# Gate products of the second FFN on unscaled int4 weights, with the group scales applied by ScalarE and the four parts added by GpSimd

## The chip, the cores and the metric

One core of a Trainium2 chip runs the whole program. The metric is the device time of one execution, in microseconds (us). The kernel before was timed three times: 2678.79 us in the median, 2674.79 to 2678.91. The profiled execution took 2678.64 us.

## What is computed

Two layers follow each other on 2 sequences of 512 tokens with 512 features, in float32. Each layer is a mixer (Mamba-2, then an attention), and beside it an FFN whose output gates it: x = x + mixer(xn) * silu(FFN(xn)). The change touches the FFN of the second layer alone. Its weights are int4 numbers with one scale for each output row and each group of 128 inputs:

```python
W[o, i] = q[o, i] * s[o, i // 128]            # q in -8..7
gate_score   = silu(einsum('bsh,ih->bsi', x, Wg))      # 512 -> 1792
intermediate = gate_score * einsum('bsh,ih->bsi', x, Wu)
out          = einsum('bsi,hi->bsh', intermediate, Wd) # 1792 -> 512
```

A group of 128 inputs is just one inner step of a 128x128 matmul tile, and a row of outputs lies on one partition of the result.

## The kernel before

The program is written engine by engine in raw instructions. Each engine has a list of work in a fixed order, and semaphores tie the lists together; nothing is scheduled by a tool. Two batches follow each other (b = 0 and b = 1, the two sequences), each as Mamba, first FFN, attention, second FFN.

**Exact products.** A matmul takes float32 operands that are rounded to fewer bits ("fp32r"). So each operand is kept as a high part (rounded by ScalarE, `w_hi`, `xh`, `hh`) and a low part (the rest, `w_lo` by GpSimd, `xl` and `hl` by VectorE). A product in three passes is hi\*xl + lo\*xh + hi\*xh (`split3`, L358 to L360). Weights that are small whole numbers have no low part, and two passes do (L1527, L1528). Engines are PE (TensorE), ACT (ScalarE), DVE (VectorE), POOL (GpSimd) and SP (SyncE, which issues the loads).

**Second FFN.** The 1792 hidden rows go in 14 stages f of 128. In stage f PE makes the gate product of f (4 inner steps k), the up product of f (4 inner steps), and then the down product of stage f-1 (4 output tiles, one step each). Gate and up tiles are int4 with group scales: DVE multiplies the raw tile by a tile of scales (`scale_tile`, L1640, into `w_f`), ACT rounds it to `w_hi` (`make_hi`, L535), POOL takes the rest (`make_lo`, L542), and PE uses three passes: 24 matmuls of 512 columns for gate and up. The down tiles stay unscaled: two passes, 8 matmuls, each output tile in a PSUM bank of its own, and DVE multiplies by the scale while it adds the bank to `fx` (`add_down`, L1654 and L1657). That makes 32 matmuls a stage.

**Elementwise work of a stage.** ACT: Silu of the gate bank to `gs` (L1597), the high part `hh` of the hidden rows (L1605), three `make_hi`. DVE: two `scale_tile`, four steps of `add_down` for stage f-2, then `hf` = up bank \* `gs` (L1672), then `hl` = `hf` - `hh` (L1675). POOL: two `make_lo`. The banks `FG`, `FG`+1 and `FU`, `FU`+1 alternate between even and odd stages for gate and up, so that PE's stage f waits for `hf` of f-2 alone. `down` waits for `hl` of its stage and, bank by bank, for the `add_down` of the stage before (semaphore `down_acc`).

**Rings.** Weight tiles come by SP into 6 raw buffers (`RAW`), and `w_hi`, `w_lo`, `w_f` have 3 (`RING`). Scale tiles of 256 KB come from memory in a ring of `QRING` = 4.

**Around it.** Ahead of the second FFN PE makes the attention's output product (8 tiles); ACT copies its last bank to `s2` (L2102, shown as `s<-ps`) and in batch 0 loads another table for a square root. After the second FFN of batch 0 the Mamba of batch 1 follows, after that of batch 1 the residual sum and the stores.

Of the kernel before, what the change touches and what calls it, by code (L numbers as in the profile page):

```python
# [52 lines left out]
QRING = 4  # L53
# [12 lines left out]
N_SCALED = 2 * MF  # L66
# [19 lines left out]
def place_memory(nc, ctx, A):  # L86
# [71 lines left out]
    with ExitStack() as scope:  # L158
# [34 lines left out]
        with ExitStack() as inner:  # L193
# [8 lines left out]
            m.w_f = sb("w_f", [P, RING, 512], scope=inner)  # L202
            m.q_scale = sb("q_scale", [P, QRING, 512], scope=inner)
            m.sq = sb("sq", [P, KX, T], scope=inner)
    with ExitStack() as scope:
# [14 lines left out]
def place_semaphores(nc, ctx):  # L220
# [47 lines left out]
    s.fx_loaded = sem("fx_loaded")  # L268
    s.ff_gs = sem("ff_gs")
# [253 lines left out]
def make_hi(act, m, s, at, n):  # L523
# [976 lines left out]
class Stage:  # L1500


    def __init__(self, eng, b, kind, i=0):
# [4 lines left out]
        self.d = number(eng, b * MF * KX)  # L1508
        self.i = i
# [21 lines left out]

def ffn_in(pe, m, s, at, kind, f, which):
# [3 lines left out]
    for k in range(KX):  # L1536
        mm = ffn_times(pe, m, kind, n, m.ps[:, (FG, FU)[which] + f % 2, :], k, m.xh[:, k, :], m.xl[:, k, :],
# [4 lines left out]
def ffn_pe(pe, m, s, b, kind):  # L1542
# [17 lines left out]

    def stage(o, f, _):
        n = o.base + first_tile(f)
        if f >= 2:
            pe.wait_ge(s.ff_h, o.h + (f - 1))
        elif kind == 0 and f == 1:
            pe.wait_ge(s.sd_ready, (b + 1) * NJ + 1)
        elif kind == 1:
# [13 lines left out]
def ffn_act(act, m, s, b, kind):  # L1581
# [3 lines left out]

    def stage(o, f, col):
# [3 lines left out]
        if kind == 0 and f < 2:  # L1590
# [10 lines left out]
        act.wait_ge(s.ff_h, o.h + (f + 1))
        if f >= 2:

            act.wait_ge(s.w_used, o.at.tiles + (n + RING))
        act.activation(m.hh[:, f % 2, :], m.hf[:, f % 2, :], ACT.Copy).then_inc(s.ff_hh, 1)  # L1605
# [3 lines left out]
    o = run_stages(act, b, kind, stage)  # L1609
# [23 lines left out]
def scale_tile(dve, m, s, at, n):  # L1633
# [10 lines left out]
def ffn_dve(dve, m, s, b, kind):  # L1644
# [15 lines left out]
    def stage(o, f, col):  # L1660
        n = o.base + first_tile(f)
        if kind == 1:
            for k in range(2 if f == 0 else 3):
                if n + RING + k < o.base + N_FFN and not down_tile(n + RING + k):
                    scale_tile(dve, m, s, o.at, n + RING + k)
# [6 lines left out]
        dve.scalar_tensor_tensor(m.hf[:, f % 2, :], m.ps[:, FU + f % 2, :], column(m.fs, MF + col) if kind == 0 else 1.0,  # L1672
# [30 lines left out]
def ffn_pool(pool, m, s, b):  # L1703

    kind = 1
    start = Stage(pool, b, kind)
    for k in range(RING):
        make_lo(pool, m, s, start.at, start.base + k)

    def stage(o, f, _):  # L1710
        n = o.base + first_tile(f)
        for k in range(2 if f == 0 else 3):
            if n + RING + k < o.base + N_FFN and not down_tile(n + RING + k):
                make_lo(pool, m, s, o.at, n + RING + k)

    run_stages(pool, b, kind, stage)
# [392 lines left out]
def att_dve(dve, m, s, b):  # L2109
# [187 lines left out]
    for k in range(RING):  # L2297
        scale_tile(dve, m, s, at, BASE_FFN1 + k)
# [340 lines left out]
```

## Time and profile before

| | us |
|---|---|
| median of 3 runs | 2678.79 |
| profiled execution | 2678.64 |
| its span, first to last instruction | 2676.8 |
| PE busy | 2558.8 (96%) |
| DVE busy | 2064.7 (77%) |
| ACT busy | 1482.9 (55%) |
| POOL busy | 1529.9 (57%) |
| second FFN of batch 0, first gate product to `hf` of the last stage | 1254.14 to 1353.01 |
| the same of batch 1 | 2562.97 to 2661.74 |

The page's first part gives for each engine the time in which it had an instruction under way. Matmuls overlap: one of 512 columns shows 0.39 us, but the next starts 0.23 us after it, so the pace of PE is read from start to start. In the timeline each row gives the start, the duration, the engine, the line, the operation with output and inputs, the shape and how many like instructions are merged (x1, x2); in brackets stands the idle time ahead of it and what ended it. ACT and DVE overlap neighbours too, by some 0.1 us.

### The profile page before, as it was taken

What the parts mean: (1) busy time and instruction counts of PE and PEld (TensorE: products, weight loads), DVE (VectorE), ACT (ScalarE), POOL (GpSimd) and SP (SyncE); (2) the same over time, 40 slices, a digit from 0 to 9 for tenths busy, and PEclk for the clock granted to TensorE, in tenths of its full rate; (3) what the DMA queues carried; (4) which work ended last, traced back from release to release, by engine and by line L of the source; (5) the groups of instructions that cost most, each with busy time, mean ns of one, the idle gap of its engine ahead of it and who ended that gap; (6) DMA issues with size and microseconds to landing.
All of it is one profiled execution on the core that took longest, in us unless ns stands there. A gap on an engine that the chain in (4) does not pass through costs nothing.

```text
span 2676.8 us, 43698 instructions
## 1 busy us (share of the span) xinstructions
PE 2558.8 (96%) x15718; PEld 2075.7 (78%) x15718; DVE 2064.7 (77%) x3174; ACT 1482.9 (55%) x3046; POOL 1529.9 (57%) x1098
## 2 busy tenths in 40 slices
PE   6899999999999979999989999999999998999998
PEld 4788888888887758967867888888888876798686
DVE  4899999999996357454788999999999943664547
ACT  5555565556555445475465555555565555545843
POOL 5566666666664456853355666666666620486532
PEclk9999999999999989999999999999999999999999
DMA  5444444444444754512634444444444433354053
GB/s 171 142 149 145 153 154 154 143 141 154 152 154 132 234 165 128 164 52 68 184 95 141 152 148 154 149 158 140 143 154 154 148 107 106 98 154 130 1 153 118
DMA packets 175893, 371.07 MB, mean 139 GB/s; under 512 B 21056, under 2 KB 22848, under 8 KB 175168
## 3 DMA queue, kind: packets, MB, share of 16 engines
q1 hardware_dynamic: 168768, 357.64, 42.1%
q10 hardware_dynamic: 6912, 10.64, 1.2%
q8 instruction: 127, 2.08, 0.3%
q14 instruction: 86, 0.70, 0.1%
HBM read 356.80 MB, written 11.40 MB: 138 GB/s over the span
## 4 chain that ended last, share of the span: by engine, by line
PE 80%; DVE 11%; ACT 3%; issue 2%; DMA 2%; POOL 0%; SPq 0%; ACTq 0%; DVEq 0%; POOLq 0%
PE ps L358 13%; PE ps L360 13%; PE ps L359 13%; PE ps L1115 4%; PE ps L1137 4%; PE ps L1139 4%; PE ps L1138 4%; PE ps L1527 3%; PE ps L1528 3%; PE ps L1103 3%; PE ps L1120 3%; PE ps L1091 2%; DVE ps L1315 2%; PE ps L1907 2%; DVE s_tok L1369 2%
## 5 line engine op out<-in xcount | busy, mean ns | idle before, releaser
L542 POOL TENSOR_TENSOR w_lo<-raw,w_hi 128x512 fp32r<-128x512 f32 x612 | 904.9, 1490 | 398.2 <-ACT w_hi L535 389.9
L535 ACT ACTIVATE w_hi<-raw 128x512 fp32r<-128x512 f32 (+1 forms) x724 | 452.9, 628 | 435.7 <-PE ps L1139 188.1
L358 PE MATMUL ps<-xl,w_hi 128*128 128x512 f32 x1472 | 598.0, 406 | 15.0 <-DVE xl L619 6.6
L360 PE MATMUL ps<-xh,w_hi 128*128 128x512 f32 x1472 | 578.0, 393 | 0.0
L359 PE MATMUL ps<-xh,w_lo 128*128 128x512 f32 x1472 | 576.3, 392 | 0.0
L1315 DVE TENSOR_TENSOR_SCAN ps<-eL,ident 128x512 f32<-128x512 f32 x256 | 459.0, 1793 | 0.5
L1224 ACT ACTIVATE Xd<-Xk,to_end 128x64 f32<-128x64 f32 x768 | 222.0, 338 | 354.9 <-DVE Xk L1307 354.9
L1427 POOL TENSOR_TENSOR yacc<-yacc,ysq 128x512 f32<-128x512 f32 x112 | 145.1, 1296 | 432.4 <-ACT ysq L1243 432.4
L358 PEld LDWEIGHTS ps<-xl,w_hi 128*128 128x128 f32 x1472 | 278.5, 189 | 78.5 <-issue 10.7
L360 PEld LDWEIGHTS ps<-xh,w_hi 128*128 128x128 f32 x1472 | 277.7, 189 | 61.6
L359 PEld LDWEIGHTS ps<-xh,w_lo 128*128 128x128 f32 x1472 | 279.1, 190 | 56.8 <-issue 3.4
L1339 DVE SCALAR_TENSOR_TENSOR hs<-ps,jp,hs 128x509 f32<-128x509 f32 (+2 forms) x384 | 286.0, 745 | 40.6 <-ACT hs L1202 32.8
L1418 POOL TENSOR_TENSOR Ce<-CT,eC 128x768 f32<-128x768 f32 x128 | 236.8, 1850 | 0.0
L1137 PE MATMUL ps<-w_hi,yl 128*128 128x512 f32 x512 | 215.3, 420 | 2.3 <-DVE yl L1329 2.3
L1139 PE MATMUL ps<-w_hi,yh 128*128 128x512 f32 x512 | 202.3, 395 | 0.0
L1138 PE MATMUL ps<-w_lo,yh 128*128 128x512 f32 x512 | 202.0, 395 | 0.0
L1115 PE MATMUL ps<-Mm,Xk 128*64 128x128 f32 x2048 | 185.3, 280 | 9.0 <-DVE Ss L1352 9.0
L1323 DVE TENSOR_TENSOR Mm<-ps,GT 128x512 f32<-128x512 f32 x256 | 175.7, 686 | 4.4
L1115 PEld LDWEIGHTS ps<-Mm,Xk 128*64 128x64 f32 x2048 | 119.9, 137 | 55.8 <-issue 55.8
L1120 PE MATMUL ps<-Ce,Ss 128*64 128x128 f32 x1536 | 151.3, 274 | 0.0
L542 POOL TENSOR_TENSOR w_lo<-w_f,w_hi 128x512 fp32r<-128x512 f32 x56 | 72.3, 1292 | 127.0 <-ACT w_hi L535 127.0
L1352 DVE SCALAR_TENSOR_TENSOR Ss<-Ss,eC,ps 128x64 f32<-128x64 f32 x512 | 121.0, 278 | 18.2 <-DVE Ss L1346 0.5
(255 smaller groups left out, 5099.5 us busy)
## 6 DMA issues: line engine op xcount, KB each, us to landing
raw<-in_wf SPq DMA_DIRECT2D x548, 256.0 KB, 4.2
eL<-step_decay SPq DMA_DIRECT2D x128, 512.0 KB, 4.2
eC<-chunk_decay SPq DMA_DIRECT2D x128, 384.0 KB, 4.5
raw<-in_wi SPq DMA_DIRECT2D x168, 256.0 KB, 2.7
raw<-mixed SPq DMA_DIRECT2D x64, 256.0 KB, 2.7
q_scale<-in_q_scales SPq DMA_DIRECT2D x56, 256.0 KB, 3.5
taps_late<-in_wf SPq DMA_DIRECT2D x18, 256.0 KB, 3.6
taps_first<-in_wf SPq DMA_DIRECT2D x18, 256.0 KB, 3.6
```

What stands on the lines that cost most here:

```text
L358: pe.matmul(out, hi, xlo, start=first, stop=False)
L359: pe.matmul(out, lo, xhi, start=False, stop=False)
L360: return pe.matmul(out, hi, xhi, start=False, stop=last)
L535: act.activation(m.w_hi[:, n % RING, :], src, ACT.Copy).then_inc(s.hi_ready, 1)
L542: pool.tensor_tensor(m.w_lo[:, n % RING, :], src, m.w_hi[:, n % RING, :].bitcast(F32), ALU.subtract).then_inc(s.lo_ready, 1)
L1115: mm = pe.matmul(out, m.Xk[:, c, r, :], m.Mm[:, k % 2, r, c * P:(c + 1) * P], start=True, stop=c == 0)
L1137: pe.matmul(out, m.yl[:, k % 2, cols], hi, start=t == 0, stop=False)
L1138: pe.matmul(out, m.yh[:, k % 2, cols], lo, start=False, stop=False)
L1139: mm = pe.matmul(out, m.yh[:, k % 2, cols], hi, start=False, stop=t == NT - 1)
L1315: dve.tensor_tensor_scan(m.ps[:, LB, :], m.eL[:, k % 2, r * T:(r + 1) * T], m.ident4[:, :], 0.0, ALU.mult, ALU.add).then_inc(s.scanned, 1)
L1339: dve.scalar_tensor_tensor(m.hs[:, k % 2, 3 - tap:T], m.ps[:, HB, 0:T - (3 - tap)], tile_param(m, o, tap, k), m.hs[:, k % 2, 3 - tap:T], A ...
L1418: pool.tensor_tensor(m.Ce[:, k % 2, :, :], m.CT[:, k % NT, P:T].unsqueeze(1).to_broadcast([P, 2, LATER]), m.eC[:, k % 4, :, :], ALU.mult). ...
```

## The change

Only the gate tiles of the second FFN change their way. They are no longer scaled by DVE: ACT turns the raw int4 tile into `w_hi` directly, there is no `w_lo`, and PE uses two passes. Since each inner step has a scale of its own, each goes to a PSUM bank of its own; three banks take turns (`gate_bank`: `FG`, `FG`+1, `FU`+1), and the up product has the one bank `FU`. ACT copies each bank to SBUF with the scale of its rows (`parts`, four a stage); POOL adds the four in three additions, the last into `gs`; ACT takes the Silu in place. ACT's `hh` of stage f-1 now stands behind the first copy of stage f. Up tiles are scaled and split as before. Scale tiles halve (`QRING` = 2, `N_SCALED` = 14), and the gate's scales come once a batch in one small load (`gate_s`, 128x56).

```diff
-QRING = 4
+QRING = 2
-N_SCALED = 2 * MF
+N_SCALED = MF
...
+def gate_bank(f, k):
+    return (FG, FG + 1, FU + 1)[(KX * f + k) % 3]
...
+    def gate_groups(o, f):
+        n = gate_tile(1, f)
+        tile_split(pe, s, o.at, n)
+        for k in range(KX):
+            q = KX * f + k
+            if q == 0:
+                pe.wait_ge(s.s2_copied, b * KX + 3)
+            elif q == 1:
+                pe.wait_ge(s.s2_copied, b * KX + KX)
+                if b + 1 < NB:
+                    pe.wait_ge(s.ln_sd, (b + 1) * 2 + 1)
+            elif q >= 3:
+                pe.wait_ge(s.gate_part, o.p * KX + (q - 2))
+            mm = ffn_times(pe, m, 0, n, m.ps[:, gate_bank(f, k), :], k, m.xh[:, k, :], m.xl[:, k, :], True, True)
+            if k < KX - 1:
+                mm.then_inc(s.gate_mm, 1)
+        mm.then_inc(s.w_used, 1)
...
+        if kind == 1:
+            gate_groups(o, f)
+            if f:
+                pe.wait_ge(s.ff_h, o.h + f)
+            ffn_in(pe, m, s, o.at, 1, f, 1)
...
+    def stage1(o, f, _):
+        n = o.base + first_tile(f)
+        if f == 0:
+            act.wait_ge(s.gate_s_loaded, (b + 1) * 16)
+        for k in range(KX):
+            if k < KX - 1:
+                act.wait_ge(s.gate_mm, o.p * (KX - 1) + ((KX - 1) * f + k + 1))
+            else:
+                act.wait_ge(s.w_used, o.at.tiles + (gate_tile(1, f) + 1 + RING))
+            act.activation(m.parts[:, k, :], m.ps[:, gate_bank(f, k), :], ACT.Copy,
+                           scale=column(m.gate_s, KX * f + k)).then_inc(s.gate_part, 1)
+            if k == 0 and f:
+                hidden_high(o, f - 1)
+        for k in (RING,) if f == 0 else range(2, 5):
+            if first_tile(f) + k < N_FFN:
+                make_hi(act, m, s, o.at, n + k)
+        act.wait_ge(s.gate_sum, o.p * 3 + (3 * f + 3))
+        act.activation(m.gs[:, f % 2, :], m.gs[:, f % 2, :], ACT.Silu).then_inc(s.ff_gs, 1)
...
     def stage(o, f, col):
         n = o.base + first_tile(f)
         if kind == 1:
-            for k in range(2 if f == 0 else 3):
-                if n + RING + k < o.base + N_FFN and not down_tile(n + RING + k):
-                    scale_tile(dve, m, s, o.at, n + RING + k)
+            if f + 1 < MF:
+                scale_tile(dve, m, s, o.at, up_tile(1, f + 1))
...
+        a, c = m.parts, m.gs[:, f % 2, :]
+        pool.wait_ge(s.gate_part, o.p * KX + (KX * f + 2))
+        pool.tensor_tensor(a[:, 1, :], a[:, 0, :], a[:, 1, :], ALU.add).then_inc(s.gate_sum, 1)
+        pool.wait_ge(s.gate_part, o.p * KX + (KX * f + 4))
+        pool.tensor_tensor(a[:, 3, :], a[:, 2, :], a[:, 3, :], ALU.add).then_inc(s.gate_sum, 1)
+        if f >= 2:
+            pool.wait_ge(s.ff_h, o.h + (f - 1))
+        pool.wait_ge(s.gate_sum, o.p * 3 + (3 * f + 2))
+        pool.tensor_tensor(c, a[:, 1, :], a[:, 3, :], ALU.add).then_inc(s.gate_sum, 1)
+        if f + 1 < MF:
+            make_lo(pool, m, s, o.at, up_tile(1, f + 1))
```

How ACT's list reads in one stage of the second FFN, before (`w_hi<-w_f` are gate and up tiles, `w_hi<-raw` is a down tile):

```order
L1605 ACTIVATE hh<-hf 128x512 [waits w_used,ff_h]
L535 ACTIVATE w_hi<-raw 128x512 [waits w_loaded4,w_used]
L535 ACTIVATE w_hi<-w_f 128x512 [waits w_scaled,w_used]
L1597 ACTIVATE gs<-ps 128x512 [waits ff_h,w_used]
L535 ACTIVATE w_hi<-w_f 128x512 [waits w_scaled,w_used]
```

and now (the first row is part 0 of the stage; `w_hi<-raw` are the down and the next gate tile):

```order
L1640 ACTIVATE parts<-ps,gate_s 128x512 [waits gate_mm]
L1628 ACTIVATE hh<-hf 128x512 [waits w_used,ff_h]
L1640 ACTIVATE parts<-ps,gate_s 128x512 [waits gate_mm] x2
L1640 ACTIVATE parts<-ps,gate_s 128x512 [waits w_used]
L546 ACTIVATE w_hi<-raw 128x512 [waits w_loaded4,w_used]
L546 ACTIVATE w_hi<-raw 128x512 [waits w_loaded5,w_used]
L546 ACTIVATE w_hi<-w_f 128x512 [waits w_scaled,w_used]
L1648 ACTIVATE gs<-gs 128x512 [waits gate_sum]
```

The Silu moved from the middle of the stage to its end, behind POOL's sum, and `hh` of the stage before moved in between the first two copies of the stage.

DVE's list from one `hl` to the next, before:

```order
L1675 TENSOR_TENSOR hl<-hf,hh 128x512 [waits ff_hh]
L1640 TENSOR_TENSOR w_f<-raw,q_scale 128x512 [waits lo_ready,q_loaded0,w_loaded5]
L1640 TENSOR_TENSOR w_f<-raw,q_scale 128x512 [waits lo_ready,q_loaded1,w_loaded0]
L1657 SCALAR_TENSOR_TENSOR fx<-ps,fs,fx 128x512 [waits down_acc,down_mm] x3
L1657 SCALAR_TENSOR_TENSOR fx<-ps,fs,fx 128x512 [waits down_acc,w_used]
L1672 SCALAR_TENSOR_TENSOR hf<-ps,gs 128x512 [waits ff_hh,w_used,ff_gs]
```

and now:

```order
L1736 TENSOR_TENSOR hl<-hf,hh 128x512 [waits ff_hh]
L1702 TENSOR_TENSOR w_f<-raw,q_scale 128x512 [waits lo_ready,q_loaded0,w_loaded0]
L1719 SCALAR_TENSOR_TENSOR fx<-ps,fs,fx 128x512 [waits down_acc,down_mm] x3
L1719 SCALAR_TENSOR_TENSOR fx<-ps,fs,fx 128x512 [waits down_acc,w_used]
L1733 SCALAR_TENSOR_TENSOR hf<-ps,gs 128x512 [waits ff_hh,w_used,ff_gs]
```

One scaling fell away; the one of the next up tile still stands between `hl` and the additions.

POOL's list in the second FFN was 28 `make_lo` in a row. Now a stage reads:

```order
L1772 TENSOR_TENSOR parts<-parts 128x512 [waits gate_part]
L1774 TENSOR_TENSOR parts<-parts 128x512 [waits gate_part]
L1778 TENSOR_TENSOR gs<-parts 128x512 [waits gate_sum,ff_h]
L553 TENSOR_TENSOR w_lo<-w_f,w_hi 128x512 [waits hi_ready]
```

Three additions of tiles in SBUF came in ahead of one `make_lo`.

## Rows read from the trace of the kernel before

**Rows 1.** The page's first part: engine, busy us (share), instructions.
```profile
PE 2558.8 (96%) x15718; PEld 2075.7 (78%) x15718; DVE 2064.7 (77%) x3174; ACT 1482.9 (55%) x3046; POOL 1529.9 (57%) x1098
```
**Rows 2.** Timeline of PE, from one gate product to the next.
```profile
1281.60 0.39 PE L358 MATMUL ps<-xl,w_hi 128*128 128x512 f32 x1
...
1287.05 0.40 PE L1527 MATMUL ps<-hl,w_hi 128*128 128x512 f32 x1
...
1288.90 0.39 PE L358 MATMUL ps<-xl,w_hi 128*128 128x512 f32 x1
```
**Rows 3.** Timeline of ACT in the same stage.
```profile
1284.53 0.63 ACT L535 ACTIVATE w_hi<-w_f 128x512 fp32r<-128x512 f32 x1 [2.10 <-PE ps L360]
1285.07 0.58 ACT L1597 ACTIVATE gs<-ps 128x512 f32<-128x512 f32 x1
...
1288.04 0.64 ACT L1605 ACTIVATE hh<-hf 128x512 fp32r<-128x512 f32 x1 [0.15 <-DVE hf L1672]
```
**Rows 4.** Timeline of DVE behind that hh.
```profile
1288.71 1.09 DVE L1675 TENSOR_TENSOR hl<-hf,hh 128x512 fp32r<-128x512 f32 x1 [0.70 <-ACT hh L1605]
1289.72 1.28 DVE L1640 TENSOR_TENSOR w_f<-raw,q_scale 128x512 f32<-128x512 int32 x2
1290.92 2.71 DVE L1657 SCALAR_TENSOR_TENSOR fx<-ps,fs,fx 128x512 f32<-128x512 f32 x4
```
**Rows 5.** Timeline of POOL in the same stage.
```profile
1285.24 1.29 POOL L542 TENSOR_TENSOR w_lo<-w_f,w_hi 128x512 fp32r<-128x512 f32 x1 [3.29 <-ACT w_hi L535]
1287.96 1.29 POOL L542 TENSOR_TENSOR w_lo<-w_f,w_hi 128x512 fp32r<-128x512 f32 x1 [1.43 <-ACT w_hi L535]
```
**Rows 6.** Instructions of L1597 (durations min/median/max in ns, first and last start).
```profile
L1597 ACT ACTIVATE gs<-ps,fs x28: 667/672/682, 852.6 to 2249.1; 128x512 f32<-128x512 f32 x28
```
**Rows 7.** Timeline of DVE, stage 0 of batch 0, with POOL idle.
```profile
1263.37 0.69 DVE L1675 TENSOR_TENSOR hl<-hf,hh 128x512 fp32r<-128x512 f32 x1 [0.70 <-ACT hh L1605]
1263.97 1.28 DVE L1640 TENSOR_TENSOR w_f<-raw,q_scale 128x512 f32<-128x512 int32 x2
```
**Rows 8.** Timeline of DVE, then of POOL, in the attention of batch 0.
```profile
1078.52 0.68 DVE L2178 TENSOR_TENSOR xn<-xn,rstd 128x512 f32<-128x512 f32 x1
1079.12 1.76 DVE L2208 TENSOR_TENSOR ta<-qb_qsq,cos 128x512 f32<-128x512 f32 x1
...
1078.56 1.77 POOL L542 TENSOR_TENSOR w_lo<-raw,w_hi 128x512 fp32r<-128x512 f32 x1
```
**Rows 9.** Timeline of POOL: additions that wait for the one before.
```profile
959.57 1.26 POOL L481 TENSOR_TENSOR taps_first<-taps_first 128x512 f32<-128x512 f32 x1
960.91 1.26 POOL L484 TENSOR_TENSOR taps_first<-taps_first 128x512 f32<-128x512 f32 x1
```
**Rows 10.** Timelines at batch 1's start and end: ACT, then DVE.
```profile
2563.71 0.58 ACT L2102 ACTIVATE s<-ps 128x512 f32<-128x512 f32 x1
...
2568.69 0.69 DVE L1672 SCALAR_TENSOR_TENSOR hf<-ps,gs 128x512 f32<-128x512 f32 x1 [8.30 <-PE ps L360]
...
2661.74 0.69 DVE L1672 SCALAR_TENSOR_TENSOR hf<-ps,gs 128x512 f32<-128x512 f32 x1 [2.18 <-issue]
```
**Rows 11.** The same of batch 0: DVE, ACT, DVE.
```profile
1258.63 0.68 DVE L1640 TENSOR_TENSOR w_f<-raw,q_scale 128x512 f32<-128x512 int32 x1
...
1260.05 1.28 ACT L1597 ACT_TABLE_LOAD   x1
...
1261.98 0.69 DVE L1672 SCALAR_TENSOR_TENSOR hf<-ps,gs 128x512 f32<-128x512 f32 x1 [2.67 <-ACT gs L1597]
...
1353.01 0.69 DVE L1672 SCALAR_TENSOR_TENSOR hf<-ps,gs 128x512 f32<-128x512 f32 x1 [2.18 <-issue]
```
**Rows 12.** Timelines of batch 0's last down product: DVE, then PE.
```profile
1355.01 2.72 DVE L1657 SCALAR_TENSOR_TENSOR fx<-ps,fs,fx 128x512 f32<-128x512 f32 x4
...
1355.90 0.47 PE L1527 MATMUL ps<-hl,w_hi 128*128 128x512 f32 x1 [1.14 <-DVE fx L1657]
...
1356.47 0.50 PE L1527 MATMUL ps<-hl,w_hi 128*128 128x512 f32 x1
```

More of the change, by code:

```diff
@@ L408, in ternary, with scaled @@
     return n in EARLY or (BASE_FFN0 <= n < BASE_ATT and n not in LATE_OUT)
+def scaled(n):
+    i = n - BASE_FFN1
+    return i == 1 or (i >= 3 and i % 3 == 0)
 def exact(n):
-    return ternary(n) or (int4(n) and down_tile(n))
+    return ternary(n) or (int4(n) and not scaled(n))
 def source(m, n):
@@ L526, in make_hi @@
     act.wait_ge(s.w_used, at.tiles + (n + 1))
-    if int4(n) and not down_tile(n):
+    if int4(n) and scaled(n):
         act.wait_ge(s.w_scaled, at.scaled + (scaled_number(n) + 1))
-        src = m.w_f[:, n % RING, :]
+        src = m.w_f[:, scaled_number(n) % RING, :]
     else:
@@ L1536, in ffn_in @@
     for k in range(KX):
-        mm = ffn_times(pe, m, kind, n, m.ps[:, (FG, FU)[which] + f % 2, :], k, m.xh[:, k, :], m.xl[:, k, :],
+        mm = ffn_times(pe, m, kind, n, m.ps[:, (FG, FU)[which] + (f % 2 if kind == 0 else 0), :], k, m.xh[:, k, :], m.xl[:, k, :],
                        k == 0, k == KX - 1)
@@ L1597, in stage @@
         act.activation(m.gs[:, f % 2, :], m.ps[:, FG + f % 2, :], ACT.Silu,
-                       scale=column(m.fs, col) if kind == 0 else 1.0).then_inc(s.ff_gs, 1)
+                       scale=column(m.fs, col)).then_inc(s.ff_gs, 1)
         if make_next[1:]:
             make_hi(act, m, s, o.at, make_next[1])
[L1601 to L1605, printed above, removed]
+        hidden_high(o, f)
         if make_next[2:]:
             make_hi(act, m, s, o.at, make_next[2])
-    o = run_stages(act, b, kind, stage)
+    o = run_stages(act, b, kind, stage1 if kind == 1 else stage)
+    if kind == 1:
+        hidden_high(o, MF - 1)
     if kind == 1 and b + 1 < NB:
@@ L1703, in ffn_pool @@
 def ffn_pool(pool, m, s, b):
[L1705 to L1708, printed above, removed]
+    make_lo(pool, m, s, Stage(pool, b, 1).at, up_tile(1, 0))
     def stage(o, f, _):
[L1711 to L1716, printed above, removed]
+        a, c = m.parts, m.gs[:, f % 2, :]
[3 more added lines that the diff above has]
+        pool.tensor_tensor(a[:, 3, :], a[:, 2, :], a[:, 3, :], ALU.add).then_inc(s.gate_sum, 1)
+        if f >= 2:
+            pool.wait_ge(s.ff_h, o.h + (f - 1))
[3 more added lines that the diff above has]
+            make_lo(pool, m, s, o.at, up_tile(1, f + 1))
+    run_stages(pool, b, 1, stage)
 NF = MQ + MK
@@ L2296, in att_dve @@
         centre0(dve, m, s, b + 1)
-    for k in range(RING):
-        scale_tile(dve, m, s, at, BASE_FFN1 + k)
+    scale_tile(dve, m, s, at, BASE_FFN1 + 1)
     if b + 1 < NB:
@@ L2386, in ffn_loads @@
             mix_steps(sp, m, s, MIX_IN_FFN[k])
-        if kind == 1 and k >= QRING and not down_tile(n) and scaled_number(n) >= QRING:
+        if kind == 1 and scaled(n) and scaled_number(n) >= QRING:
             load_scales(sp, m, s, at, scaled_number(n))
```

39 lines of the change are left out of this document (23 added, 16 removed).

## The prediction

> **What bounds the kernel now.** I read the page's first part, then the timelines of each engine in the second FFN, then its two ends. PE is busy 96% of the span [rows 1], and matmuls overlap, so the question is whether it ever waits. In a stage of the second FFN it does not: the gate product of one stage starts at 1281.60, the down product at 1287.05, the next gate product at 1288.90 [rows 2]. That is 5.45 us for 24 three-pass matmuls (0.227 each), 1.85 for the 8 of down (0.231 each), 7.30 a stage. ACT stood idle 2.10 us ahead of one of its instructions [rows 3], POOL 3.29 and 1.43 ahead of its two [rows 5]; both have room. So in the second FFN PE's own count of matmuls is the bound, and what the change takes from it is worth the full price until a chain through the other engines gets longer than PE's stage.
>
> **What it removes.** Four matmuls a stage, 28 stages: 112 x 0.227 = 25.4 us. PE's stage falls to 16 x 0.231 + 12 x 0.227 = 6.42 us. One scaling on DVE, one `make_lo` on POOL and one 256 KB scale tile a stage go too; none of them was waited for, so they are worth nothing by themselves. The new small load of gate scales is issued at the head of the FFN's loads, during the attention; I cost it at nothing, covered by the output product.
>
> **What it adds.** ACT: four copies from PSUM with a column of scales. The nearest row is the first FFN's Silu from PSUM with such a column, 0.672 us [rows 6], against 0.58 without one [rows 3]; I take 0.67. ACT then has nine instructions a stage; the 0.63 ones follow each other at 0.54 [rows 3], so about 5 us of 6.42. POOL: three additions at 1.29 and one `make_lo`, 1.29 [rows 5], 5.2 us of 6.42. Neither is over PE's time. The order is what costs.
>
> **The new chain.** The Silu needs the sum, the sum needs parts 0 to 3, and parts 1 to 3 stand on ACT behind `hh` of the stage before, which needs `hf` of the stage before, which needs that stage's Silu. That is a loop once a stage, and none of it is PE. From the start of `hh` (0.00):
> - `hh` takes 0.63; `hl` follows 0.03 later [rows 3, 4]; DVE's scaling starts 0.60 after `hl` [rows 7], at 1.26, and takes 0.68.
> - Part 1 starts at 0.54 and ends at 1.21; POOL starts 0.08 after an ACT end (1284.53 + 0.63, then 1285.24) [rows 3, 5], so the first addition asks at 1.29.
> - Now these two meet. DVE and POOL do not work side by side when both of DVE's inputs lie in SBUF: `hl` at 1288.71 started while POOL ran until 1289.25 and took 1.09 instead of 0.69, ending 0.55 after POOL [rows 4, 5, 7]. The other way round, POOL at 1078.56 came 0.04 after a DVE instruction with both inputs in SBUF (1078.52, 0.68), took 1.77 instead of 1.29 and ended 1.13 after it; the next DVE one, which asked at 1079.12 while POOL was already waiting, lost its turn and took 1.76 [rows 8]. Who asks first goes first. Here DVE's scaling asks at 1.26, POOL at 1.29. I take DVE as first: the scaling ends at 1.94, the first addition at 1.94 + 1.13 = 3.07.
> - Second addition 4.36. The third waits for it; such a pair starts 0.08 after the end (1.34 from start to start for 1.26) [rows 9]: 4.44 to 5.73. I take 0.05 from POOL to ACT, which no row shows; between 0.03 and 0.08 it is worth 0.05 a stage at most. Silu from SBUF, as ACT's other copies from there, 0.63: 6.41. `hf` 0.03 later, 0.69: 7.13. The next `hh` at **7.16**.
>
> The Trainium skill, page "SBUF — State Buffer", section "Who interferes with whom", says the same and more strictly: a DVE instruction with two SBUF inputs and a GpSimd one that reads SBUF exclude each other for the whole instruction, whoever starts first; it is the rule that speaks against putting three additions beside DVE's work. By its full block the first addition would end at 1.94 + 1.29 = 3.23, the stage would be 7.32 and the sum below 3.8 us higher, 2686; the rows show that the loser saves about 0.15 of its start, and I go by the rows.
>
> PE's own loop is shorter. Part 0 must be out of its bank before the fourth inner step: its two matmuls, 0.66 to the result, 0.67 to copy, 0.16 until PE starts again [rows 12]: 1.49 against 1.38 of the three inner steps, which with a slower restart gives some 6.6 us a stage. So PE will wait about half a us in each stage, mostly ahead of the fourth inner step, since ACT reaches part 0 only after the late Silu. The last stage has no scaling behind `hl`; there the first addition asks at 1.29 and is done at 2.58, and the interval is 7.16 - 0.49 = 6.67.
>
> **The two starts.** The second inner step now waits for ACT's last copy of the attention output, since it takes that bank. In batch 1 the copy ends at 2564.29 [rows 10]; PE starts 0.16 later [rows 12], the result is there 0.66 after that (0.23 to the second matmul, 0.39 for it, 0.04 to the next engine), part 1 by 2565.78, the first addition asks at 2565.86; three additions take 3.95, and `hf` of stage 0 starts at 2570.5, where it now starts at 2568.69 [rows 10]: 1.8 later. In batch 0 the additions run from 1257.0 (2.89 after the first gate product, as in batch 1), and the scaling that now starts at 1258.63 meets the second one, ends 0.55 after it, at 1260.15; then `make_hi` 0.67, the table load of 1.28, Silu: `hf` at 1262.8 instead of 1261.98 [rows 11], 0.8 later. Nothing else at the starts: one DVE scaling of the three ahead of the FFN is left, and it is early.
>
> **The sum.** From `hf` of stage 0 to `hf` of stage 13 the kernel now takes 2661.74 - 2568.69 = 93.05 us in batch 1 and 1353.01 - 1261.98 = 91.03 in batch 0 [rows 10, 11]. With the change 12 x 7.16 + 6.67 = 92.6 in both. Batch 1: -0.5 + 1.8 = +1.3. Batch 0: +1.6 + 0.8 = +2.4. What follows `hf` of stage 13 (`hh`, `hl`, the additions, down, the residual) is in the same order as before and moves with it. Together +3.7 on the profiled execution's 2678.64: **2682.3, forecast 2682 us**; the profiled execution lies 0.15 under the median of the runs, which changes nothing. With 0.03 us more or less in the chain it is 0.8 more or less; for two or three such errors I hold 2679 to 2686 for this case. The measurement of this kernel tells about 0.2%, 5.4 us, from no change, so this case is mostly "the same": the 25.4 us are taken away whole by the chain.
>
> **Rivals.**
> 1. *POOL asks first* (slower). The two ask 0.03 us apart, and a copy of 0.64 instead of 0.67 turns it. Then the first addition goes at 1.29 and ends at 2.58, and the scaling is held until 3.13. Behind it stand the four additions of the down product two stages back, 2.71 together [rows 4]: from 3.05 to 5.76. PE's fourth down bank waits for the last of them: 5.92, next group 0.57 later [rows 12] at 6.49, first gate result at 7.15, part 0, and `hh` behind it 0.57 later: 7.7 a stage, over the 7.30 of now. From the point where the scaling ends later than about 2.6, DVE decides and not the sum. 11 x 7.7 + 7.1 (nothing to add yet) + 6.7 = 98.5: batch 1 +7.3, batch 0 +8.3, **2694**. For it: the margin; and a waiting POOL is served ahead of DVE's next [rows 8]. Against it: 0.672 is a tight row, and with 0.04 of lead DVE was served.
> 2. *They hardly disturb each other* (faster). If the first addition can run at 1.29 and the scaling too, or if the additions fall elsewhere, the stage is 6.67: 13 x 6.67 = 86.7, batch 1 -6.3 + 1.8, batch 0 -4.3, **2670**. Against it stands every overlap in rows 4 and 8.
> 3. *PE stays the bound* at 6.42: 2678.6 - 25.4, with the starts' 1 to 3 given back, about **2655**. The loop alone, without any contention, is 6.67, so this needs several of my durations to be wrong at once.
> That the change does not do what it says (four matmuls fewer a stage) is excluded by the order of PE's list.
>
> **Chances.** Forecast case 0.48; rival 1 0.28; rival 2 0.17; rival 3 and the rest 0.07. In the forecast case some 0.29 lies within 0.2% and 0.19 over it. Slower by over 0.2%: 0.19 + 0.28 + 0.03 = 0.5; within: 0.3; faster: 0.2. The range takes in rivals 1 and 2, as far as 2669 and 2695; 2679 to 2686 is the forecast's own.
>
> **What would show it.** In the timeline of a stage: gate products to gate products 7.1 to 7.2 apart; POOL's first addition 1.7 to 1.9 long and the scaling 0.68; PE's gap ahead of the fourth inner step; Silu started by POOL. Rival 1 shows a scaling of about 1.8 us and PE waiting for the `fx` of DVE in the down product; rival 2 an addition of 1.3 and a scaling of 0.7 and stages of 6.7. I am wrong if PE has no gaps, or if its gaps end by something else than ACT's parts, `hf` or `fx`, such as a weight tile.

## The result and the profile after

The change costs 5.6 us. Over 17 runs each the median is 2682.88 us (2681.31 to 2686.00) after the change and 2677.25 (2674.79 to 2678.91) before it; the ratio is 1.0023 with a 95% interval from 1.0015 to 1.0030. The profiled execution of the changed kernel took 2682.88 us, its span 2680.8. So 112 matmuls are gone, and the time is up by 0.23%, just over the 0.2% that the prediction took as the least that can be told from nothing.

The page of the changed kernel, first part, then the chain that ended last, by engine:

```profile
PE 2548.0 (95%) x15606; PEld 2050.0 (76%) x15606; DVE 2042.7 (76%) x3146; ACT 1546.0 (58%) x3158; POOL 1613.0 (60%) x1154
...
PE 73%; DVE 12%; ACT 5%; POOL 5%; issue 2%; DMA 1%; ACTq 0%; SPq 0%; POOLq 0%; DVEq 0%
```

Against [rows 1] PE has its 112 instructions less, yet its busy time fell by only 10.8 us and not by the 25.4 that they took. Part of this is how a busy time is made: a matmul that starts after a wait shows 0.50 us where others show 0.39. POOL has 83 us more, from 84 additions of about 1.3 us less 28 `make_lo`, and some of the additions are longer than 1.3.

One stage of batch 0, where [rows 2 to 5] showed it before. The timelines of ACT, DVE, POOL and PE (start, duration, engine, line, operation, how many; in brackets the idle time ahead and what ended it):

```profile
1290.49 0.67 ACT L1640 ACTIVATE parts<-ps,gate_s 128x512 f32<-128x512 f32 x1
1291.34 0.63 ACT L1628 ACTIVATE hh<-hf 128x512 fp32r<-128x512 f32 x1 [0.18 <-DVE hf L1733]
1291.88 1.83 ACT L1640 ACTIVATE parts<-ps,gate_s 128x512 f32<-128x512 f32 x3
...
1297.17 0.63 ACT L1648 ACTIVATE gs<-gs 128x512 f32<-128x512 f32 x1 [1.81 <-POOL gs L1778]
1298.56 0.63 ACT L1628 ACTIVATE hh<-hf 128x512 fp32r<-128x512 f32 x1 [0.18 <-DVE hf L1733]
...
1292.00 0.69 DVE L1736 TENSOR_TENSOR hl<-hf,hh 128x512 fp32r<-128x512 f32 x1 [0.70 <-ACT hh L1628]
1292.61 0.69 DVE L1702 TENSOR_TENSOR w_f<-raw,q_scale 128x512 f32<-128x512 int32 x1
1293.21 2.72 DVE L1719 SCALAR_TENSOR_TENSOR fx<-ps,fs,fx 128x512 f32<-128x512 f32 x4
1297.84 0.69 DVE L1733 SCALAR_TENSOR_TENSOR hf<-ps,gs 128x512 f32<-128x512 f32 x1 [1.90 <-ACT gs L1648]
...
1299.84 0.69 DVE L1702 TENSOR_TENSOR w_f<-raw,q_scale 128x512 f32<-128x512 int32 x1
...
1292.63 1.83 POOL L1772 TENSOR_TENSOR parts<-parts 128x512 f32<-128x512 f32 x1 [1.46 <-ACT parts L1640]
1294.41 1.29 POOL L1774 TENSOR_TENSOR parts<-parts 128x512 f32<-128x512 f32 x1
1295.85 1.28 POOL L1778 TENSOR_TENSOR gs<-parts 128x512 f32<-128x512 f32 x1
...
1299.85 1.83 POOL L1772 TENSOR_TENSOR parts<-parts 128x512 f32<-128x512 f32 x1 [1.47 <-ACT parts L1640]
...
1290.46 0.39 PE L1540 MATMUL ps<-xh,w_hi 128*128 128x512 f32 x1
1291.21 0.50 PE L1539 MATMUL ps<-xl,w_hi 128*128 128x512 f32 x1 [0.36 <-POOL w_lo L553]
1291.55 0.39 PE L1540 MATMUL ps<-xh,w_hi 128*128 128x512 f32 x1
...
1295.99 0.50 PE L1539 MATMUL ps<-hl,w_hi 128*128 128x512 f32 x1
...
1298.43 0.50 PE L1539 MATMUL ps<-xl,w_hi 128*128 128x512 f32 x1 [0.35 <-ACT parts L1640]
```

From `hh` to `hh` it is 7.22 us. The rows can be read as a ring: `hh` at 1291.34, the copies behind it, the three additions of POOL, the Silu that POOL released, `hf` that the Silu released, `hh` that `hf` released. None of it is PE. PE waits ahead of the fourth inner step of the gate product: 0.75 us from the start before it instead of 0.23, and 0.34 to the start behind it. What is named there has to be read with care. At 1291.21 the trace names a `w_lo`, but part 0 ended at the same moment (1290.49 + 0.67 = 1291.16), and it is part 0 for which PE's list waits at this place; the same instruction one stage on names part 0. PE is held in a second place that the prediction did not have: the fourth bank of the down product (1295.99) starts 0.30 after the matmul before it, and the next 0.34 after that, since the last `fx` ends at 1295.93.

The waits of the changed kernel between 1275 and 1340 us, nine stages (waiting instruction, what ended the wait, us in total, times, longest):

```profile
DVE hf L1733 <- ACT gs L1648: 17.1, 9, 1.9
ACT gs L1648 <- POOL gs L1778: 16.4, 9, 1.8
POOL parts L1772 <- ACT parts L1640: 13.2, 9, 1.5
PEld ps L1539 <- ACT parts L1640: 6.9, 9, 0.8
PEld ps L1539 <- DVE fx L1719: 3.9, 14, 0.4
```

The first three are the ring, and each engine of it waits once a stage. In the same stretch before, no engine waited for POOL at all, and none for ACT's Silu; the largest waits there were POOL's for ACT's `w_hi` (42.5 us) and ACT's for PE (33.3 us).

**Where the time went.** `hf` of stage 0 starts 9.22 us after the first gate product in batch 0 (1252.57 to 1261.79) and 7.51 in batch 1 (2564.70 to 2572.21); before it was 7.84 and 5.72. From `hf` of stage 0 to that of stage 13 it is 93.36 and 93.39 us; before 91.03 and 93.05 [rows 10, 11]. So the FFN of batch 0 is longer by 1.4 + 2.3 and that of batch 1 by 1.8 + 0.3, together 5.8 us, which agrees with the 5.6 between the medians. The spans differ by 4.0 only, because in this one execution the first gate product of batch 0 came 1.6 us earlier, and what lies between and behind the two FFNs took 0.3 less. The eight experiments' executions have the same list ahead of that point and reach it between 1251.73 and 1254.13, so single executions scatter by more than that; 1254.14 before and 1252.57 after are one execution each.

### The profile page after: what moved, and what is told of

Its sections match the earlier page's. It is cut to its first block, busy times and chain, and to the rows that moved or that the text cites. A ratio compares the mean times of both kernels' runs of the same rounds, so it can differ in the third digit from the quotient of the medians.

```text
span 2680.8 us, 43589 instructions
## 1 busy us (share of the span) xinstructions
PE 2548.0 (95%) x15606; PEld 2050.0 (76%) x15606; DVE 2042.7 (76%) x3146; ACT 1546.0 (58%) x3158; POOL 1613.0 (60%) x1154
## 4 chain that ended last, share of the span: by engine, by line
PE 73%; DVE 12%; ACT 5%; POOL 5%; issue 2%; DMA 1%; ACTq 0%; SPq 0%; POOLq 0%; DVEq 0%
PE ps L364 12%; PE ps L366 11%; PE ps L365 11%; PE ps L1126 4%; PE ps L1148 4%; PE ps L1150 4%; PE ps L1149 4%; PE ps L1114 3%; PE ps L1131 3%; PE ps L1539 3%; PE ps L1540 3%; PE ps L1102 2%; POOL parts L1772 2%; DVE ps L1326 2%; DVE s_tok L1380 2%
## 5 line engine op out<-in xcount | busy, mean ns | idle before, releaser
L546 ACT ACTIVATE w_hi<-raw 128x512 fp32r<-128x512 f32 (+1 forms) x752 | 468.1, 628 | 428.3 <-PE ps L1150 188.2
L364 PE MATMUL ps<-xl,w_hi 128*128 128x512 f32 x1360 | 552.1, 406 | 15.5 <-DVE xl L630 7.0
L366 PE MATMUL ps<-xh,w_hi 128*128 128x512 f32 x1360 | 533.2, 392 | 0.0
L365 PE MATMUL ps<-xh,w_lo 128*128 128x512 f32 x1360 | 531.9, 391 | 0.0
L364 PEld LDWEIGHTS ps<-xl,w_hi 128*128 128x128 f32 x1360 | 256.9, 189 | 74.4 <-issue 11.2
L366 PEld LDWEIGHTS ps<-xh,w_hi 128*128 128x128 f32 x1360 | 256.3, 188 | 57.6
L365 PEld LDWEIGHTS ps<-xh,w_lo 128*128 128x128 f32 x1360 | 257.4, 189 | 51.6 <-issue 2.2
L1539 PE MATMUL ps<-xl,w_hi 128*128 128x512 f32 x336 | 135.7, 404 | 13.5 <-POOL w_lo L553 7.6
```

The lines of the kernel that those rows point to most:

```text
L364: pe.matmul(out, hi, xlo, start=first, stop=False)
L365: pe.matmul(out, lo, xhi, start=False, stop=False)
L366: return pe.matmul(out, hi, xhi, start=False, stop=last)
L546: act.activation(m.w_hi[:, n % RING, :], src, ACT.Copy).then_inc(s.hi_ready, 1)
```

## The experiments

The theory was the ring as predicted: additions on POOL in the loop, the first of them held by DVE's scaling because the scaling asks 0.03 us earlier, and PE with room. The rivals that the result left: that another term makes up the 7.2 us and the held addition is only beside it; that who asks first does not matter; that PE's missing matmuls are used up by something in PE itself. The first four runs shared one chip and 18 runs of the kernel before (median 2677.91, 2675.74 to 2680.70).

**The scaling away from the addition.** The scaling of the up tile goes between `hf` and `hl`, where DVE waits for `hh` anyway.

```diff
-            if f + 1 < MF:
-                scale_tile(dve, m, s, o.at, up_tile(1, f + 1))
+            if f == 0:
+                scale_tile(dve, m, s, o.at, up_tile(1, 1))
...
                                  m.gs[:, f % 2, :], ALU.mult, ALU.mult).then_inc(s.ff_h, 1)
+        if kind == 1 and f + 2 < MF:
+            scale_tile(dve, m, s, o.at, up_tile(1, f + 2))
```

> The changed kernel with one edit: DVE scales the up tile of two stages on between hf and hl instead of behind hl. My theory (the loop hh, part 1, sums, Silu, hf sets the stage, and POOL's first addition loses 0.54 us in it to the scaling): the first addition falls from 1.83 to about 1.3 us, the stage from 7.22 to about 6.7, the time by 24 x 0.5 = 12 to about 2670 us. Rival (PE's wait for part 0's bank, or ACT's order, sets the stage, the overlap is harmless): stage and time as in the changed kernel, 2682 to 2684. Rival (DVE and POOL just swap who waits): scaling 1.8 us long, no gain.

Measured: 2671.85 us (2670.10 to 2672.82), ratio 0.9975 [0.9964, 0.9986]. From its timelines of DVE and POOL, a stage of batch 0:

```profile
1296.32 0.68 DVE L1702 TENSOR_TENSOR w_f<-raw,q_scale 128x512 f32<-128x512 int32 x1
1297.10 0.69 DVE L1738 TENSOR_TENSOR hl<-hf,hh 128x512 fp32r<-128x512 f32 x1
...
1297.72 1.30 POOL L1774 TENSOR_TENSOR parts<-parts 128x512 f32<-128x512 f32 x1 [1.46 <-ACT parts L1640]
1298.99 1.29 POOL L1776 TENSOR_TENSOR parts<-parts 128x512 f32<-128x512 f32 x1
1300.43 1.29 POOL L1780 TENSOR_TENSOR gs<-parts 128x512 f32<-128x512 f32 x1
```

The first addition is 1.30 long now and the stages 6.70; from first to last `hf` it is 87.08 and 87.02 us. The same instructions in another order are 11 us faster than the changed kernel by the medians (13 by the ratios, 12.6 from first to last `hf` of the two batches) and 6 faster than the one before. So the held addition is worth 0.52 of each stage, as the ring says. `hl` ends at 1297.79, 0.07 after the addition began, and neither is longer for it.

**Who asks first.** A DVE instruction of one column (0.21 us) stands between `hl` and the scaling, so that POOL asks first.

```diff
+            m.tiny = sb("tiny", [P, MF], scope=inner)
...
             if f + 1 < MF:
+                if f:
+                    dve.tensor_scalar(m.tiny[:, f:f + 1], m.fs[:, 0:1], m.fs[:, 1:2], None, ALU.mult)
                 scale_tile(dve, m, s, o.at, up_tile(1, f + 1))
```

> The changed kernel with one DVE instruction of one column (a multiplication into a spare column) between hl and the scaling, in each stage from 1 on. Theory (who asks first keeps the other out, and the scaling leads by only 0.02 to 0.04 us): some 0.06 us more on DVE hands the turn to POOL; first addition 1.3 us, scaling about 1.8, the additions of down late, stage 7.7, time +12, about 2695 us. Rival (the loop is what counts and DVE has 1.9 us to spare): no change, within 1 us of 2683. Rival (POOL's first addition is no longer held, so it gets faster): about 2670.

Measured: 2692.67 us (2689.89 to 2693.87), ratio 1.0051 [1.0036, 1.0066], stages of 7.63 (7.09 and 7.11 for the first two, 7.2 for the last). Its timelines of DVE, POOL and PE:

```profile
1294.46 0.21 DVE L1728 TENSOR_SCALAR tiny<-fs 128x1 f32<-128x1 f32 x1
1294.58 1.73 DVE L1703 TENSOR_TENSOR w_f<-raw,q_scale 128x512 f32<-128x512 int32 x1
...
1294.47 1.29 POOL L1775 TENSOR_TENSOR parts<-parts 128x512 f32<-128x512 f32 x1 [1.96 <-ACT parts L1641]
1295.72 1.75 POOL L1777 TENSOR_TENSOR parts<-parts 128x512 f32<-128x512 f32 x1
...
1297.12 0.47 PE L1540 MATMUL ps<-hl,w_hi 128*128 128x512 f32 x1 [0.31 <-DVE fx L1720]
```

An instruction of one column costs nine us (from first to last `hf` 97.75 and 97.70 us for 93.36 and 93.39); 12 were expected, for stages of 7.7. The turn has changed hands: POOL began at 1294.47, the scaling asked at 1294.58, took 1.73 and ended 0.55 after POOL's first addition. The four `fx` behind it start at 1296.24 and are late and PE's down product waits for them. This is rival 1 of the prediction, at 7.63 instead of the 7.7 worked out there. What it adds: after the scaling had been held once, the second addition was held by the scaling (1.75), so the two alternate.

**PE's own work put back.** The low pass of the gate product is made twice, which gives PE back the 112 matmuls.

```diff
+            pe.matmul(m.ps[:, gate_bank(f, k), :], w_part(m, n, k)[0], m.xl[:, k, :], start=True, stop=False)
-            mm = ffn_times(pe, m, 0, n, m.ps[:, gate_bank(f, k), :], k, m.xh[:, k, :], m.xl[:, k, :], True, True)
+            mm = ffn_times(pe, m, 0, n, m.ps[:, gate_bank(f, k), :], k, m.xh[:, k, :], m.xl[:, k, :], False, True)
```

> The changed kernel with the gate's third matmul put back as a repeat of the low product (the low part of x counts twice in the gate product): 112 matmuls more on PE, the chain through ACT, POOL and DVE as it is. Theory (PE waits for that chain): PE has 0.8 us a stage to spare of which 0.92 is asked, so +2 to +5 us, 2685 to 2688. Rival (PE's count still is the bound): +25 us, about 2708.

Measured: 2683.65 us (2680.63 to 2686.75), ratio 1.0020 [1.0011, 1.0030], against 1.0023 without them. 25.4 us of matmuls put back cost nothing that the times can tell (0.8 us between the medians; the two FFNs together are 0.45 longer in the traces). That is less than the 2 to 5 us expected. Between 1275 and 1340 us its view of waits has the ring as before and no wait of PE:

```profile
DVE hf L1734 <- ACT gs L1649: 17.2, 9, 1.9
ACT gs L1649 <- POOL gs L1779: 10.8, 9, 1.4
```

From `hf` to `hf` it has 7.22 to 7.27 like the changed kernel, and only in the last intervals before the end 7.29 and 7.30, which is PE's own count of [rows 2]: the expectation had let PE's count bind in every stage. The ring and the old bound lie 0.08 us apart; that is why a change that takes so much from PE moves the time so little.

**The ring cut short.** `hh` goes behind part 1, so that the additions no longer wait for it; on DVE the order of a stage is scaling, `fx` of the first down bank, `hl` of the stage before, the other three `fx`, `hf`.

```diff
-            if k == 0 and f:
+            if k == 1 and f:
                 hidden_high(o, f - 1)
...
             if f >= 2:
-                add_down(o, f - 2)
+                add_down(o, f - 2, (0,))
+            if f:
+                low(o, f - 1)
+            if f >= 2:
+                add_down(o, f - 2, (1, 2, 3))
...
```

The rest of the edit takes `hl` out of its old place behind `hf` and puts the last one behind the loop.

> The changed kernel with the order taken apart: ACT makes hh behind part 1 instead of part 0; DVE's stage is scaling, first bank of the down additions, hl of the stage before, the other three banks, hf. Theory: parts 0 and 1 and with them the first addition no longer hang on hf of the stage before, and scaling and hl meet no addition that matters; what is left is PE's own loop over part 0's bank, 6.6 us a stage: 24 x 0.6 = 15 less than the changed kernel, about 2667 us. Rival (hl now meets the first addition and makes down late): 7.2 a stage, no gain. Rival (PE free at 6.42): 2662.

Measured: 2669.65 us (2667.85 to 2670.85), ratio 0.9967 [0.9954, 0.9979], stages of 6.59. That is 13 us less than the changed kernel by the medians and 15 by the ratios, where 15 was expected. Its timelines of DVE and POOL:

```profile
1290.98 1.38 DVE L1709 TENSOR_TENSOR hl<-hf,hh 128x512 fp32r<-128x512 f32 x1
...
1290.50 1.30 POOL L1781 TENSOR_TENSOR parts<-parts 128x512 f32<-128x512 f32 x1 [0.88 <-ACT parts L1640]
```

Here `hl` is the one that is held (1.38), and nobody waits for it. The ring of additions is off the path, and what is left is PE's own loop over part 0's bank, forecast as "some 6.6": the only wait of PE in these stages is the one for part 0, 0.3 us each.

**The start.** On top of the last kernel: the second inner step takes the bank `FU`+1, which is free, and only the third waits for the attention's last copy.

```diff
-    return (FG, FG + 1, FU + 1)[(KX * f + k) % 3]
+    return (FG, FU + 1, FG + 1)[(KX * f + k) % 3]
...
             elif q == 1:
-                pe.wait_ge(s.s2_copied, b * KX + KX)
                 if b + 1 < NB:
                     pe.wait_ge(s.ln_sd, (b + 1) * 2 + 1)
+            elif q == 2:
+                pe.wait_ge(s.s2_copied, b * KX + KX)
```

> The kernel of the split order with one more edit: the gate's steps take the banks in the order FG, FU+1, FG+1, so that the copy of the attention output is waited for by the third inner step instead of the second. Theory (the second step stands 0.6 us idle at each start, and that delays the first sum): 0.3 to 0.5 us less at each start, in all about 1 us under the split order, 2668 to 2669 us, which the times can hardly tell; the trace can: the gap ahead of the second step goes. Rival: the gap only moves to the third step and nothing is won.

Measured: 2666.66 us (2664.87 to 2668.01), ratio 0.9960 [0.9947, 0.9974], on another chip whose runs of the kernel before have the median 2676.98. The `hf` of stage 0 in batch 1 comes 7.16 us after the first gate product instead of 7.51; batch 0 stays at 9.2, since there the scaling and the table load set it. So the gain of 0.3 to 0.5 us expected at each start came in one of two. The gap ahead of the second step is gone, as expected, and a shorter one of 0.30 us stands ahead of the third. 0.35 us is less than the medians can tell.

**An up step in the gap.** On top of this the first inner step of the up product goes ahead of the gate's fourth, to fill PE's wait for part 0.

```diff
+            if k == KX - 1:
+                tile_split(pe, s, o.at, up_tile(1, f))
+                if f:
+                    pe.wait_ge(s.ff_h, o.h + f)
+                ffn_times(pe, m, 1, up_tile(1, f), m.ps[:, FU, :], 0, m.xh[:, 0, :], m.xl[:, 0, :], True, False)
...
+            for k in range(1, KX):
+                mm = ffn_times(pe, m, 1, up_tile(1, f), m.ps[:, FU, :], k, m.xh[:, k, :], m.xl[:, k, :], False, k == KX - 1)
+            mm.then_inc(s.w_used, 1)
```

> The same with the up product's first inner step (three matmuls) placed ahead of the gate's fourth, which waits for part 0 to leave its bank. Theory (in the split order PE's own loop over part 0's bank sets 6.59 us a stage): that wait is covered by 0.68 us of other work, and the stage falls to about 6.5, where the down tile's high part and hf are next; 24 x 0.06 to 0.1 = 2 us less, about 2667 us. Rival (the fourth part comes later and the sum with it, and the loop through hf binds again): 6.7 or more, 2671 us or more.

Measured: 2668.00 us (2665.13 to 2671.89), ratio 0.9969 [0.9958, 0.9981]. The time lies between the two expectations. The stages take 6.5 and 6.6 by turns, 0.03 less than before on average: the wait for part 0 is gone, and one for the up tile's `w_lo` (0.4 us at most) stands in its place. But the first two intervals of batch 0 were 8.08 and 7.58 us instead of 6.27 and 6.65, with PE at half its clock for a while. Two more runs were made for this, on the chip of the first four (before, in the same minutes: 2675.92, 2673.89 to 2680.01). The first is the same program again:

> The same program as in the run before (the first inner step of the up product ahead of the gate's fourth, in all stages). There PE stood idle for 3.39 us in batch 0 ahead of that up step, and the granted clock behind it was 0.50 until about 1269.5; the first two intervals were 8.08 and 7.58 us, where e5_start_banks had 6.27 and 6.65 after an idle of 3.04 at full clock. If the idle stretch and the order bring the low clock: again a stretch at 0.50, about 2.5 us in batch 0, and a median near 2668. If it was an accident of that one execution: no stretch at 0.50, first intervals of about 6.4 and 6.7, and a span near 2665.

The second keeps the old order in stages 0 and 1:

```diff
-            if k == KX - 1:
+            if k == KX - 1 and f >= 2:
...
             gate_groups(o, f)
+            if f < 2:
+                if f:
+                    pe.wait_ge(s.ff_h, o.h + f)
+                ffn_in(pe, m, s, o.at, 1, f, 1)
...
```

> As e6_up_step_between, but stages 0 and 1 keep the order of e5_start_banks. If the low clock behind the 3.39 us of idle is what e6 lost: no such stretch (idle 3.04 as in e5), first intervals 6.27 and about 6.6, later ones alternating 6.5 and 6.65, median 2666 or up to 1 us less, so the up step is worth at most half a us in 28 stages. If the order of the up step itself costs: 2668 as e6. Rival: it wins, 6.4 in every stage, 2662.

Measured: 2668.88 us (2666.57 to 2670.03), ratio 0.9971 [0.9960, 0.9983], for the program repeated, and 2665.38 (2664.22 to 2667.89), ratio 0.9961 [0.9947, 0.9974], for the second. The repeated program, in windows of batch 0's start (from and to, length, then busy us and instructions of each engine, the granted clock of PE as a share of 2.4 GHz, DMA share, GB/s):

```profile
core 0: us, PE busy (x) PEld busy (x) DVE busy (x) ACT busy (x) POOL busy (x), PEclk, DMA share, GB/s
1260.00:1263.00 3.00, 1.22 (x5) 1.07 (x6) 1.67 (x3) 2.99 (x6) 1.45 (x2) 0.96 0.46 124
1263.00:1266.00 3.00, 3.00 (x8) 2.32 (x8) 0.99 (x1) 1.89 (x4) 2.15 (x3) 0.50 0.28 79
1266.00:1269.50 3.50, 3.50 (x16) 2.78 (x16) 1.46 (x3) 1.46 (x3) 2.15 (x2) 0.97 0.36 128
```

The kernel with the late start:

```profile
1263.00:1266.00 3.00, 3.00 (x15) 2.47 (x14) 1.56 (x2) 2.74 (x6) 2.50 (x2) 1.00 0.42 158
```

PE's timeline where PE comes back, in the first execution, then in the repeated program:

```profile
1264.01 0.76 PE L364 MATMUL ps<-xl,w_hi 128*128 128x512 f32 x1 [3.39 <-DVE hf L1748]
...
1261.79 0.47 PE L364 MATMUL ps<-xl,w_hi 128*128 128x512 f32 x1 [3.40 <-DVE hf L1748]
...
1262.79 0.62 PE L1540 MATMUL ps<-xh,w_hi 128*128 128x512 f32 x1
```

The same in the kernel with the late start:

```profile
1262.50 0.50 PE L1539 MATMUL ps<-xl,w_hi 128*128 128x512 f32 x1 [3.04 <-ACT parts L1651]
```

In both executions of the first program PE stood idle for 3.4 us ahead of that up step, and a stretch with the granted clock at 0.50, that is 1.2 GHz, came with it: eight matmuls in 3 us instead of fifteen. In the first execution PE came back to the low clock at once and kept it until about 1269.5. In the second the first five matmuls started 0.23 to 0.30 us apart, as at the full clock, and only from 1262.79 to 1266.19 were they 0.43 apart. With an idle time of 3.04 in the same place the clock stayed at 1.00, in both kernels that were looked at. So the first case of the repeated run was met: the low clock was no accident of one execution. The late start has 6.26 and 6.64 as first intervals, and batch 0 takes 85.11 us from first to last `hf` against 87.83 and 86.82 in the two executions at the low clock. That is 1.7 to 2.7 us lost, and the up step wins 0.03 a stage, some 0.3 us a batch. So in the traces the low clock took more than the up step won. The medians of the repeated program and of the late start are 3.5 us apart, but the intervals of their ratios overlap, and the spans of the two profiled executions (2664.3 and 2664.9) do not show it. Against the kernel without the up step the gain (0.9961 and 0.9960) cannot be told from nothing.

**The best version** is thus the changed kernel with the split order and the new bank order; the up step adds nothing that can be told. It is 0.4% (ten us) faster than the kernel before and 0.6% faster than the change as it was made.

## Why the prediction was right, and where its sum was off

**The bound and what is removed.** PE's stage before was its own count, and the four matmuls are gone whole. That the 25.4 us would all be taken away by a ring outside PE is what the stage rows show: 7.22 us against 7.30, with PE waiting for `parts` and `fx` in between. The third pass put back shows that PE had room for all but 0.08 us a stage of it.

**The ring, step by step.** The forecast had 7.16 us a stage; 7.22 to 7.24 were measured in the middle stages. Counted from `hh` at 1291.34: the first addition begins at 1.29, as forecast. It ends at 3.12 and not 3.07, but the second begins at 3.07 and ends at 4.36, as forecast. The third begins at 4.51 and not at 4.44: such a pair was costed at 0.08 from end to start [rows 9] and takes 0.15 here. The Silu starts 0.04 after POOL (0.05 assumed), and the rest is right to 0.01 us. So the one mis-sized term of the ring is the wait of the third addition for the second. The list says what is different: from stage 2 on the third addition waits for `ff_h` as well (`if f >= 2`), for an `hf` that is long done. POOL's rows of stage 1, which has no such wait:

```profile
1265.59 1.30 POOL L1774 TENSOR_TENSOR parts<-parts 128x512 f32<-128x512 f32 x1
1266.97 1.29 POOL L1778 TENSOR_TENSOR gs<-parts 128x512 f32<-128x512 f32 x1
```

Here it is 1266.97 after 1266.89, 0.08 us, and above 1295.85 after 1295.70, 0.15. In stages 0 and 1 of both batches, here and in the first four experiments, it is 0.07 to 0.09, and in the later stages of these kernels 0.14 or 0.15. So the difference goes with the second wait (no run takes it out of a later stage), and the first intervals, `hf` of stage 0 to that of stage 1, are 7.16 and 7.15, as forecast. The other 11 middle intervals of two batches make 1.5 of the two us that the sum came out short. Last intervals: 6.69 and 6.71 for 6.67.

**Who asks first.** This was the place where the prediction could have gone to 2670 or 2694, and the margin was even smaller than worked out: in the rows above the scaling starts at 1299.84 and the addition at 1299.85. The scaling leads by 0.01 or 0.02 us in all 24 stages in which the two meet, and the addition takes 1.82 to 1.84 in each; in the other four, the first and the last of each batch, it takes 1.30 to 1.37. The prediction gave this turn 0.48, on a lead of 0.03 that was smaller still; that it chose the right side was in part luck. Moving the one or the other gave 6.70 and 7.63 us a stage, where rivals 2 and 1 had 6.67 and 7.7. Rival 1 was thus right as a mechanism. Of rival 2 only the price of the ring without the held addition was right; that the two hardly disturb each other is refuted by the 1.83. The rule of the Trainium skill, page "SBUF — State Buffer", section "Who interferes with whom", agrees in who excludes whom. On the size of it the rows decide: the held addition takes 1.83 us, and ends 1.16 after the scaling does, not its full 1.29; the held scaling ends 0.55 after the addition, where it takes 0.69 alone. By the full block the prediction's sum had 7.32 for the middle stages, where its own costs had 7.16.

**The starts.** Batch 1's was forecast at +1.8 and is +1.79. Its rows of PE:

```profile
2564.93 0.40 PE L1540 MATMUL ps<-xh,w_hi 128*128 128x512 f32 x1
2566.07 0.50 PE L1539 MATMUL ps<-xl,w_hi 128*128 128x512 f32 x1 [0.74 <-ACT s L2168]
```

Batch 0's was forecast at +0.8 and is +1.4. Its rows, DVE and then POOL:

```profile
1253.80 3.60 DVE L672 TENSOR_TENSOR xn<-xn,rstd 128x512 f32<-128x512 f32 x4
1257.32 1.77 DVE L1702 TENSOR_TENSOR w_f<-raw,q_scale 128x512 f32<-128x512 int32 x1
...
1255.47 1.37 POOL L1772 TENSOR_TENSOR parts<-parts 128x512 f32<-128x512 f32 x1 [3.20 <-ACT parts L1640]
1256.80 1.75 POOL L1774 TENSOR_TENSOR parts<-parts 128x512 f32<-128x512 f32 x1
```

The prediction let the scaling meet the second addition and end 0.55 after it; it does (1259.09 after 1258.55). What it left out is that the second addition is itself held, by the last of four `xn` multiplications with both inputs in SBUF: 1.75 instead of 1.29. That is the 0.5 us, and it goes on through the scaling, the table load and the Silu.

**The sum.** Forecast +3.7 us; measured 5.8 in the traces and 5.6 between the medians. The difference of 2.1 is 0.76 and 0.79 in the intervals and 0.6 at batch 0's start. The number itself, 2682 against 2682.88, is closer than its working, and that is luck: the execution that the prediction started from (2678.64) lay 1.4 us above the median of the longer series (2677.25). Its own range for this case, 2679 to 2686, holds the result, which lies on the line between "the same" and slower: +0.23%, with 0.2% as the bound.

That what follows `hf` of stage 13 "moves with it" holds in its sum and not in its rows. PE now stands idle longer ahead of the last down product, 3.67 and 3.65 us instead of 1.14 [rows 12], and runs it at the low clock (0.50 granted between 1357 and 1363), its matmuls 0.43 apart:

```profile
1358.04 0.76 PE L1539 MATMUL ps<-hl,w_hi 128*128 128x512 f32 x1 [3.67 <-DVE fx L1719]
```

Its last matmul starts 6.01 us after that `hf` in both batches, where it was 5.12 and 5.11. Little of it arrives: from that `hf` to the first gate product of batch 1 it is 1209.55 us (1209.96 before), and from that of batch 1 to the end of the span 15.2 (15.1).

**PE's gap** was forecast at about half a us, mostly ahead of the fourth inner step, and is 0.52 there, and 0.11 more in the start behind it. But the prediction's own stages, 7.16 less 6.42, leave PE 0.74 idle; of the 0.80 measured the rest, 0.18, is the down product's wait for the last `fx`, which sets nothing. PE's own loop was forecast at some 6.6 and showed as 6.59 once the ring was cut.

## What to carry to other kernels

When work is taken from the engine that sets the pace, draw the ring of other engines that would set it next, from one `start` row to the same row a stage later, with every wait in it; here it was worth 7.2 us against 7.3, and the order of the lists decided more (6.6 to 7.6) than the work removed (0.9). Where DVE instructions with two SBUF inputs and POOL instructions fall together, look which of them somebody waits for, and place the other where its engine waits anyway. A lead of 0.01 or 0.02 us between two that meet held in 24 stages of 24, but 0.21 us more on one side turned it and cost nine us: put an order there on purpose.

## What the runs showed of the hardware

- The turn between DVE and POOL was decided by leads of 0.01 or 0.02 us (1299.84 before 1299.85), 24 times of 24: the first went undisturbed, the second took 1.83 instead of 1.29. An instruction of one column in front of the scaling turned it.
- Ahead of an addition that depends on the one before, POOL lost 0.08 us in [rows 9] and 0.15 here, with a semaphore of another engine waited for as well, although it had long been reached. Where the list lacks that second wait (stages 0 and 1) it lost 0.07 or 0.08 in this kernel too.
- Two execution records of one program show a stretch at a clock of 0.50 with an idle time of PE of 3.4 us, and two of its neighbours 1.00 behind 3.04 in the same place. The stretch lasted until about 1269.5 in the first record, and in the second from 1262.79, one us after PE had come back, to 1266.19; the batch was 1.7 to 2.7 us longer. The length of the idle time alone does not settle it: the changed kernel has another place, with 16 matmuls of 128 columns behind 2.92 us of idle, and there the granted clock is 0.53 from 848 to 851. Why the cases lie on different sides was not looked into.

```profile
848.09 3.63 PE L1203 MATMUL ps<-ident,s_tok 128*128 128x128 f32 x16 [2.92 <-DVE s_tok L1380]
```
